# Cross-attention scores in two groups of 64 array rows, two head tiles per block, in a pre-LayerNorm decoder layer

## The chip, the core and the metric

The kernel runs on one core of one Trainium2 chip. The metric is device time in microseconds (us) of one execution: the median of three runs of the kernel before is 641.05 us. The profile is that of one further execution. Its engines are named as the profile names them: PE (TensorE matmuls), PEld (TensorE weight loads, which can lie under matmuls), DVE (VectorE), ACT (ScalarE), POOL (GpSimd) and SP (which issues the DMAs here).

## The reference

A decoder layer over x of 16 sequences x 128 positions x 256 channels, in float32:

```python
x = x + self_attention(layernorm(x))            # 8 heads of 64, rope, causal window of 64
x = x + cross_attention(layernorm(x), ctx)      # 16 heads of 64
x = x + ffn(layernorm(x))                       # 256 -> 1024, gelu, layernorm, 1024 -> 256, ternary weights

# cross_attention, for each of 16 sequences and 16 heads
scores = einsum('bhid,bhjd->bhij', qh, kh) / sqrt(64)
scores = where(tril, scores, -inf)
out    = einsum('bhij,bhjd->bhid', softmax(scores), vh)
```

## The kernel before

The 16 sequences go in 8 pairs ("groups" `G`; `NB` = 2 sequences in a group). Eight steps of self-attention come first (`a_step`, phase `A`), then eight of cross-attention (`b_step`, phase `X`). The feed-forward part (phase `C`) of group i-1 and of group i-2 is woven into cross step i, and so are the projections of group i+1. Steps 0, 1, 2 and 7 are written out, steps 3 to 6 are a loop (on VectorE and GpSimd step 6 is written out too). Each engine has its own program, written out by hand in the order in which it is to run, and runs it strictly in that order; semaphores tie the programs together. There is no scheduler: the sequence of calls in the four functions `b_step` (TensorE, ScalarE, VectorE, GpSimd) is the schedule.

A cross step handles 8 tiles of 4 heads (128 queries x 512 = 4 x 128 keys), tiles 0 to 3 for the first sequence of the pair, 4 to 7 for the second. A tile t passes through:

- `b_s` on TensorE, L383 and L386: the causal mask is written into the score bank `ps_s[t % 2]` by a bf16 product with the identity, then two float32 products add the scores. Two heads lie in one product: `q_t` holds head pairs on 128 partitions, and `k_t` holds each head's keys beside zeros (`[P, pair, NB, 2, P]`), so that 128 x 256 results come out of 128 array rows of which half meet zeros;
- `max_sub` on VectorE (L993, L999): row maximum and subtraction into `prob`, which frees the score bank (`subbed`);
- `exp` on ScalarE (L715), `row_sum` on VectorE (L1004, L1007), `p_norm` on GpSimd (L1282);
- `tr` on TensorE (L395): four transposes into the single bank `ps_t`, which `pt_copy` on ScalarE (L706) copies to `probT` before the next `tr` may start;
- for every two tiles (a pair w) `av` on TensorE (L408), 8 products with 64 output columns each into the upper or lower half of `ps_o`; then `o_hi` (ScalarE, L706) and `o_lo` (VectorE, L1011) split the result into two parts for `b_out` (L351 to L353, 24 products into `ps_x`).

The projections `b_q` and `b_k` (L351 to L353, four calls of 12 products of 256 columns each) and `b_v` (four calls of 6 products of 512 columns) and the feed-forward matmuls `c_fc` (L495, L496, 8 products a sequence) and `c_tr` (L505, 8 transposes) share the two banks `ps_p[0]` and `ps_p[1]`. Which copy must have emptied the bank is listed in `x_freed`; a `b_v` of the next group waits besides for the `c_gelu` of the bank (`g_ready`). `c_out` (L512, L513) and the LayerNorm transposes share `ps_x`, so `c_out` of the first sequence waits until VectorE's `x_lo` of phase C has read it. ScalarE needs the table of a function loaded before it uses it: a load stands wherever exp follows gelu or gelu follows exp.

Of the kernel before, what the change touches and what calls it, by code (L numbers as in the profile page):

```python
# [30 lines left out]
HD = 64  # L31
# [49 lines left out]
class AttentionPhase(Phase):  # L81
# [18 lines left out]
    def tile(self, t):  # L100

        raise NotImplementedError

    def pairs_of(self, b):

        return max(t for t in range(self.T) if self.tile(t)[0] == b) // 2 + 1
# [6 lines left out]
class SelfPhase(AttentionPhase):  # L113
# [6 lines left out]
    def tile(self, t):  # L120
        return t % NB, t // NB
# [9 lines left out]
class CrossPhase(AttentionPhase):  # L131
# [8 lines left out]
    def tile(self, t):  # L140
        return t // TH, t % TH
# [25 lines left out]
def decoder_program(nc, x_d, ctxT_d, wqkv_d, wout_d, wx_d, wfcT_d, wprojT_d, lnw_d, lnb_d, const_d, out_d):  # L167
    with ExitStack() as ctx:
# [62 lines left out]
        r_k = region(16384)  # L231
        k_t = sb("k_t", [P, H2 // 2, NB, 2, P], at=r_k)
# [112 lines left out]
        def _(pe):  # L345
# [33 lines left out]
            def scores(ph, i, t, mask):  # L379

                b, q = ph.tile(t)
                wait_if(pe, ph.subbed, i * ph.T + max(t - 1, 0))
                mm(ps_s[t % 2][:, :], ident_b[:, :], mask[:, :, :], start=True, stop=False)  # L383
                for s in range(2):
                    pair = 2 * q + s
                    last = mm(ps_s[t % 2][:, s * 2 * P:(s + 1) * 2 * P], q_t[:, pair, b * T:(b + 1) * T],  # L386
                              k_t[:, pair, b, :, :], start=False, stop=s == 1)
                last.then_inc(ph.s_ready, 1)

# [9 lines left out]
            def av(ph, i, w, v):  # L399

                pe.wait_ge(ph.pt_ready, i * ph.T + 2 * w + 2)
                wait_if(pe, ph.ol_ready, i * ph.W + max(w - 1, 0))
                for s in range(2):
                    t = 2 * w + s
                    b, q = ph.tile(t)
                    for h in range(TH):
                        head, col = q * TH + h, (2 * s + h // 2) * P
                        last = mm(ps_o[w % 2][HD * (h % 2):HD * (h % 2 + 1), col:col + P],  # L408
                                  v[:, b, head * HD:(head + 1) * HD], probT[:, t % 2, h * P:(h + 1) * P],
                                  start=True, stop=True)  # L410
                last.then_inc(ph.av_done, 1)

            def project_out(ph, i, b, wh, wl, nj):
                pe.wait_ge(ph.ol_ready, i * ph.W + ph.pairs_of(b))
# [24 lines left out]
            def a_s(i, t):  # L439
                pe.wait_ge(A.qk_ready, 4 * i + 2 * (t // NB) + 2)  # L440
                scores(A, i, t, mask_w)
# [35 lines left out]
            def b_s(i, t):  # L477
# [3 lines left out]
                scores(X, i, t, mask_c)  # L481
# [99 lines left out]
            pe.wait_ge(k_zeroed, 3)  # L581
# [17 lines left out]
            def b_step(i, n, m, mo):  # L599

                b_s(i, 0)
                b_s(i, 1)
# [4 lines left out]
                b_s(i, 2)  # L607
# [4 lines left out]
                b_s(i, 3)  # L612
# [3 lines left out]
                tr(X, i, 0)  # L616
                b_s(i, 4)
# [3 lines left out]
                b_s(i, 5)  # L621
# [7 lines left out]
                av(X, i, 0, vB)  # L629
                tr(X, i, 2)  # L630
                b_s(i, 6)
# [21 lines left out]
                av(X, i, 2, vB)  # L653
                tr(X, i, 6)
# [4 lines left out]
                else:  # L659
                    c_fc(m, 1, C.g_ready, 4 * m + 1)  # L660
                tr(X, i, 7)
                if n is not None and m is not None:
                    for s in range(2):
                        b_v(n, 0, s, (C.g_ready, 4 * m + 3))
                av(X, i, 3, vB)
                if n is not None:
                    for c in range(4):
                        b_q(n, c)
                if n is not None:
                    for c in range(4):  # L670
                        b_k(n, c)
# [32 lines left out]
        def _(act):  # L704
# [23 lines left out]
            def a_v(n, b):  # L728
                act.wait_ge(A.pj_ready, n * A.U + 4 + b + 1)
                if not (isinstance(n, int) and n == 0):  # L730
                    act.wait_ge(A.av_done, (n - 1) * A.W + A.pairs_of(b))
                copy(vA[:, b, :], ps_p[b][:, :]).then_inc(A.v_ready, 1)

            def a_place(n, c):
# [4 lines left out]
                for j in range(2):  # L739
                    pair = 2 * (c // 2) + j  # L740
                    for ab in range(2):
# [3 lines left out]
                        for h in range(2):  # L745
                            row, src = HD * ab + 32 * h, HD * j + 32 * h
                            last = copy(k_t[row:row + 32, pair, :, h, :],
# [56 lines left out]
            def b_v(n, b, s):  # L804
# [5 lines left out]
                else:  # L810
                    act.wait_ge(X.av_done, (n - 1) * X.W + X.pairs_of(b))
# [67 lines left out]
            def b_step(i, n, m, mo):  # L879
                exp(X, i, 0)  # L880
                exp(X, i, 1)
                exp(X, i, 2)
# [4 lines left out]
                pt_copy(X, i, 0)  # L887
                exp(X, i, 3)
                if n is not None:
                    ctx_hi(n)  # L890
                if mo is not None:
                    c_hi(mo, 0)
                if m is None:
                    abs_sum(0)
                exp(X, i, 4)
                pt_copy(X, i, 1)
                if m is not None:
                    x_hi(C, m)
# [545 lines left out]
```

## Time and profile before

| | |
|---|---|
| runs | 639.34, 641.05, 641.38 us; median 641.05 |
| profiled execution | 641.55 us, span of its instructions 639.8 us, mean granted clock 0.989 |
| PE busy | 577.1 us (90% of the span) |
| DVE, ACT, POOL busy | 455.8 (71%), 368.1 (58%), 256.3 us (40%) |
| cross steps 0 to 7 | from 216.75 to 609.7 us of the span |
| one of steps 2 to 6 | 51.1 to 51.3 us |

Busy time of PE counts overlapping matmuls once. A matmul shows a duration longer than its spacing, since it is pipelined: how long a run of matmuls holds TensorE is read from the chain of waits, where pieces stand end to end.

### The profile page before, as it was taken

How to read it: one execution, taken by the hardware profiler on the slowest of the kernel's cores; microseconds unless marked ns; L12 is line 12 of the kernel's file. 1: busy time of each engine (PE TensorE's matmuls, PEld its weight loads, DVE VectorE, ACT ScalarE, POOL GpSimd, SP SyncE). 2: the span in 40 equal slices, each digit the busy share in tenths (PEclk: the TensorE clock that was granted, in tenths of full speed). 3: DMA queues.
4: the chain of work that ended last, by engine and by line, in shares of the span. 5: the costliest groups of instructions: out<-in, count | busy, mean ns of one | idle time of the engine just before them, and what ended most of it. 6: DMA issues, size and time to landing. Idle time of an engine off the chain costs nothing.

```text
span 639.8 us, 12232 instructions
## 1 busy us (share of the span) xinstructions
PE 577.1 (90%) x4236; PEld 509.6 (80%) x4274; DVE 455.8 (71%) x925; ACT 368.1 (58%) x675; POOL 256.3 (40%) x248
## 2 busy tenths in 40 slices
PE   2789899899989979969999999999999999999975
PEld 2678778777877858958978978988988898898865
DVE  6887788789775686885498388388479569549645
ACT  3777977887885375246365456446535535635431
POOL 2674466457445250144044134224415414404420
PEclk9899999999999999989999999999999999999979
DMA  8111001000000310000000000000001000000000
GB/s 287 61 35 34 1 33 33 0 33 33 33 18 1 127 38 2 2 16 1 1 18 2 1 1 18 1 0 16 0 0 66 16 0 0 17 0 2 17 1 33
DMA packets 10847, 15.95 MB, mean 25 GB/s; under 512 B 704, under 2 KB 8640, under 8 KB 10816
## 3 DMA queue, kind: packets, MB, share of 16 engines
q1 hardware_dynamic: 10816, 15.54, 7.3%
q8 instruction: 19, 0.31, 0.2%
q14 instruction: 12, 0.10, 0.1%
HBM read 13.44 MB, written 2.10 MB: 24 GB/s over the span
## 4 chain that ended last, share of the span: by engine, by line
PE 72%; ACT 12%; issue 8%; DVE 6%; POOL 2%; DMA 0%; ACTq 0%; DVEq 0%; POOLq 0%
PE ps_s L386 10%; PE ps_p L351 10%; PE ps_p L353 9%; PE ps_p L352 9%; ACT k_t L706 7%; PE ps_t L395 6%; PE ps_o L408 6%; ACT q_t L706 3%; PE ps_x L351 2%; PE ps_x L353 2%; PE ps_x L352 2%; PE ps_p L495 2%; PE ps_p L496 2%; PE ps_x L512 2%; PE ps_x L513 2%
## 5 line engine op out<-in xcount | busy, mean ns | idle before, releaser
L1282 POOL TENSOR_TENSOR prob<-prob,rc 128x512 f32<-128x512 f32 x96 | 99.5, 1040 | 282.1 <-DVE rc L1007 282.0
L715 ACT ACTIVATE prob<-prob 128x512 f32<-128x512 f32 x96 | 59.7, 630 | 117.6 <-DVE prob L999 117.4
L386 PE MATMUL ps_s<-k_t,q_t 128*128 128x256 f32 x384 | 100.0, 383 | 5.0 <-ACT q_t L706 2.5
L993 DVE TENSOR_REDUCE mx<-ps_s 128x4 f32<-128x512 f32 x96 | 65.5, 682 | 34.6 <-PE ps_s L386 34.6
L386 PEld LDWEIGHTS ps_s<-k_t,q_t 128*128 128x128 f32 x384 | 74.6, 194 | 10.5 <-issue 0.3
L1004 DVE TENSOR_REDUCE sm<-prob 128x4 f32<-128x512 f32 x96 | 64.8, 675 | 15.1 <-ACT prob L715 15.1
L999 DVE TENSOR_TENSOR prob<-ps_s,mx 128x512 f32<-128x512 f32 x96 | 66.4, 691 | 6.3
L706 ACT ACTIVATE probT<-ps_t 128x512 f32<-128x512 f32 x96 | 56.9, 592 | 21.3 <-PE ps_t L395 21.0
L395 PE MATMUL ps_t<-const,prob 128*128 128x128 f32 x384 | 60.4, 280 | 5.3 <-ACT probT L706 3.2
L1092 DVE COPY k_t<-ps_p 64x512 f32<-64x512 f32 x32 | 22.1, 689 | 54.8 <-PE ps_p L353 54.2
L395 PEld LDWEIGHTS ps_t<-const,prob 128*128 128x128 f32 x384 | 43.4, 142 | 17.5 <-issue 8.1
L706 ACT ACTIVATE k_t<-ropec 32x256 f32<-32x256 f32 x128 | 52.9, 414 | 6.3 <-POOL ropec L1289 4.8
L1289 POOL TENSOR_TENSOR ropec<-ropec,ropes 128x256 f32<-128x256 f32 x64 | 47.4, 764 | 15.2 <-DVE ropes L1028 14.9
L408 PE MATMUL ps_o<-probT,vB 128*64 128x128 f32 x512 | 35.9, 283 | 15.4 <-issue 9.7
L408 PEld LDWEIGHTS ps_o<-probT,vB 128*64 128x64 f32 x512 | 28.2, 139 | 24.4 <-issue 18.3
L351 PE MATMUL ps_p<-xh,w1h 128*128 128x256 f32 x128 | 39.5, 309 | 2.3 <-DVE xl L987 1.5
L1011 DVE TENSOR_TENSOR ol<-ps_o,oh 128x512 fp32r<-128x512 f32 x48 | 32.8, 682 | 9.2 <-ACT oh L706 9.0
L1152 DVE BATCH_NORM_STATS2 gstats<-g 128x6 f32<-128x512 f32 x32 | 20.5, 683 | 23.9 <-ACT g L868 23.9
L351 PE MATMUL ps_x<-w,oh 128*128 128x256 f32 x128 | 37.5, 293 | 0.1
L1352 POOL TENSOR_TENSOR g<-g,lnw_bc 128x1024 f32<-128x1024 f32 x14 | 33.7, 2404 | 8.3 <-DVE g L1163 8.3
L351 PE MATMUL ps_p<-ch,w 128*128 128x256 f32 x128 | 36.9, 288 | 0.0
L352 PE MATMUL ps_p<-xl,w1h 128*128 128x256 f32 x128 | 36.7, 287 | 0.0
(140 smaller groups left out, 1671.1 us busy)
## 6 DMA issues: line engine op xcount, KB each, us to landing
stage<-wx SPq DMA_DIRECT2D x8, 512.0 KB, 3.3
craw<-ctxT SPq DMA_DIRECT2D x8, 256.0 KB, 2.5
out<-x_sb SPq DMA_DIRECT2D x8, 256.0 KB, 2.1
x_sb<-x SPq DMA_DIRECT2D x1, 1792.0 KB, 13.2
w1raw<-wqkv SPq DMA_DIRECT2D x3, 512.0 KB, 6.9
fraw<-wfcT SPq DMA_DIRECT2D x1, 1024.0 KB, 4.8
fraw<-wprojT SPq DMA_DIRECT2D x1, 1024.0 KB, 7.4
woraw<-wout SPq DMA_DIRECT2D x1, 512.0 KB, 8.6
```

Source lines behind the costliest of these rows:

```text
L351: mm(out, lh, rh, start=first, stop=False)
L352: mm(out, lh, rl, start=False, stop=False)
L353: return mm(out, ll, rh, start=False, stop=last)
L386: last = mm(ps_s[t % 2][:, s * 2 * P:(s + 1) * 2 * P], q_t[:, pair, b * T:(b + 1) * T], k_t[:, pair, b, :, :], start=False, stop=s == 1)
L395: last = nc.tensor.transpose(ps_t[:, h * P:(h + 1) * P], prob[:, t % 4, h * P:(h + 1) * P], ident)
L408: last = mm(ps_o[w % 2][HD * (h % 2):HD * (h % 2 + 1), col:col + P], v[:, b, head * HD:(head + 1) * HD], probT[:, t % 2, h * P:(h + 1) * P ...
L706: return nc.scalar.activation(out, in_, ACT.Copy)
L715: nc.scalar.activation(prob[:, t % 4, :], prob[:, t % 4, :], ACT.Exp, scale=SCALE).then_inc(ph.exped, 1)
L993: nc.vector.reduce_max(mx[:, t % 4, :], s, AX_X).then_inc(ph.maxed, 1)
L999: tt(prob[:, t % 4, :].rearrange("p (h k) -> p h k", h=TH), s, bcast(mx[:, t % 4, :], P), ALU.subtract).then_inc(ph.subbed, 1)
L1004: nc.vector.reduce_sum(sm[:, t % 4, :], prob[:, t % 4, :].rearrange("p (h k) -> p h k", h=TH), AX_X).then_inc(ph.summed, 1)
L1282: tt(p, p, bcast(rc[:, t % 4, :], P), ALU.mult).then_inc(ph.normed, 1)
```

## The change

The scores of the cross-attention are made for a block of two tiles at a time. `b_s(i, w)` writes the mask into both score banks, then issues eight products of 64 contraction rows x 128 x 128, head by head: the even head of a pair uses partitions 0 to 63 and bank `ps_s[0]`, the odd head partitions 64 to 127 and bank `ps_s[1]`. A tile therefore holds the even or the odd heads of four pairs, not four heads in a row. The zeros in `k_t` are no longer needed there: `k_t` becomes `[P, pair, GT]`, the evacuation `b_k` is one copy of 128 partitions where it was two of 64, and the two GpSimd memsets between the phases go. Self-attention keeps its way under the name `k_z`. The calls in all of the `b_step` functions but that of GpSimd are put in another order.

```diff
-            def b_s(i, t):
+            def b_s(i, w):
                 pe.wait_ge(X.q_ready, 4 * i + 4)
                 pe.wait_ge(X.ka_ready, 2 * i + 2)
                 pe.wait_ge(X.kd_ready, 2 * i + 2)
-                scores(X, i, t, mask_c)
+                wait_if(pe, X.subbed, i * T2 + 2 * w)
+                for h in range(2):
+                    mm(ps_s[h][:, :], ident_b[:, :], mask_c[:, :, :], start=True, stop=False)
+                for s in range(TH):
+                    b, pair = w // 2, 4 * (w % 2) + s
+                    for h in range(2):
+                        r = slice(HD * h, HD * h + HD)
+                        last = mm(ps_s[h][:, s * P:(s + 1) * P], q_t[r, pair, b * T:(b + 1) * T],
+                                  k_t[r, pair, b * T:(b + 1) * T], start=False, stop=s == TH - 1)
+                last.then_inc(X.s_ready, 2)
...
+                tr(X, i, 5)
+                if n is not None and m is not None:
+                    b_v(n, 0, 0, (C.g_ready, 4 * m + 3))
+                av(X, i, 2, vB)
+                if n is not None and m is not None:
+                    b_v(n, 0, 1, (C.g_ready, 4 * m + 3))
+                if n is not None:
+                    b_q(n, 0)
+                    b_q(n, 1)
+                tr(X, i, 6)
+                if n is not None:
+                    b_q(n, 2)
+                    b_q(n, 3)
                 tr(X, i, 7)
...
+                if n is not None:
+                    b_k(n, 0)
+                    b_k(n, 1)
                 av(X, i, 3, vB)
                 if n is not None:
...
+                    b_k(n, 2)
+                    b_k(n, 3)
...
-                for h in range(2):
-                    r = slice(HD * h, HD * h + HD)
-                    last = copy(k_t[r, 2 * c:2 * c + 2, :, h, :],
-                                ps_p[c % 2][r, :].rearrange("p (j b n) -> p j b n", j=2, b=NB))
-                last.then_inc(X.ka_ready, 1)
+                copy(k_t[:, 2 * c:2 * c + 2, :], ps_p[c % 2][:, :].rearrange("p (j n) -> p j n", j=2)
+                     ).then_inc(X.ka_ready, 1)
```

What the new sequence of calls makes of the programs is shown at three places of step 2; the loop has the same order. Line numbers are those of each kernel.

On TensorE, from the LayerNorm transposes of the feed-forward part (`fn`) to `av` of tiles 2 and 3; before (`...` stands for further alternations of L512 and L513, 16 products in all):

```order
L359 MATMUL ps_x<-const,fn 128x128 x4
L408 MATMUL ps_o<-probT,vB 64x128 x8
L395 MATMUL ps_t<-const,prob 128x128 x4
L383 MATMUL ps_s<-mask_c,ident_b 128x512
L386 MATMUL ps_s<-k_t,q_t 128x256 x2
L505 MATMUL ps_p<-const,g_78 128x128 x8
L395 MATMUL ps_t<-const,prob 128x128 x4
L383 MATMUL ps_s<-mask_c,ident_b 128x512
L386 MATMUL ps_s<-k_t,q_t 128x256 x2
L512 MATMUL ps_x<-wpj,hTh 128x256
...
L408 MATMUL ps_o<-probT,vB 64x128 x8
```

and now (L514 and L515 are `c_out`, L385 is `tr`, L395 is `av`, L476 and L481 are a block's masks and scores):

```order
L360 MATMUL ps_x<-const,fn 128x128 x4
L395 MATMUL ps_o<-probT,vB 64x128 x8
L476 MATMUL ps_s<-mask_c,ident_b 128x512 x2
L481 MATMUL ps_s<-k_t,q_t 128x128 x8
L514 MATMUL ps_x<-wpj,hTh 128x256
...
L385 MATMUL ps_t<-const,prob 128x128 x4
L507 MATMUL ps_p<-const,g_78 128x128 x8
L385 MATMUL ps_t<-const,prob 128x128 x4
L395 MATMUL ps_o<-probT,vB 64x128 x8
```

`c_out` has moved ahead of the third `tr`, and nothing stands any more between the fourth `tr` and the second `av`.

On ScalarE, around the two gelus (`g_77`, `g_78` are the two sequences' buffers); before:

```order
L706 ACTIVATE hTh<-ps_p 128x512 x2
L715 ACTIVATE prob<-prob 128x512
L706 ACTIVATE probT<-ps_t 128x512
L715 ACTIVATE prob<-prob 128x512
L706 ACTIVATE oh<-ps_o 128x512
L706 ACTIVATE probT<-ps_t 128x512 x2
L868 ACT_TABLE_LOAD
L868 ACTIVATE g_77<-ps_p 128x512 x2
L706 ACTIVATE oh<-ps_o 128x512
L706 ACTIVATE probT<-ps_t 128x512
L868 ACTIVATE g_78<-ps_p 128x512 x2
```

and now:

```order
L710 ACTIVATE hTh<-ps_p 128x512 x2
L719 ACTIVATE prob<-prob 128x512
L710 ACTIVATE probT<-ps_t 128x512
L710 ACTIVATE oh<-ps_o 128x512
L719 ACTIVATE prob<-prob 128x512
L869 ACT_TABLE_LOAD
L869 ACTIVATE g_77<-ps_p 128x512 x2
L710 ACTIVATE probT<-ps_t 128x512
L719 ACT_TABLE_LOAD
L719 ACTIVATE prob<-prob 128x512
L869 ACT_TABLE_LOAD
L869 ACTIVATE g_78<-ps_p 128x512 x2
```

The exp of tile 7 has moved between the two gelus, and with it two more table loads.

On ScalarE at the end of the step; before:

```order
L868 ACTIVATE g_78<-ps_p 128x512 x2
L706 ACTIVATE probT<-ps_t 128x512
L706 ACTIVATE vB<-ps_p 128x512 x2
L706 ACTIVATE oh<-ps_o 128x512
L706 ACTIVATE q_t<-ps_p 128x512 x4
L706 ACTIVATE k_t<-ps_p 64x4x128 x4
```

and now:

```order
L710 ACTIVATE vB<-ps_p 128x512
L710 ACTIVATE q_t<-ps_p 128x512 x2
L710 ACTIVATE probT<-ps_t 128x512
L710 ACTIVATE q_t<-ps_p 128x512 x2
L710 ACTIVATE probT<-ps_t 128x512
L710 ACTIVATE oh<-ps_o 128x512
L710 ACTIVATE k_t<-ps_p 128x512 x2
```

The copy of the last `av` (`oh`) now stands directly ahead of the copies of `b_k` 0 and 1 (`k_t`), behind those of `b_q`.

## Rows read from the trace of the kernel before

**Rows 1.** The page: busy time by engine; the chain that ended last, by engine.
```profile
PE 577.1 (90%) x4236; PEld 509.6 (80%) x4274; DVE 455.8 (71%) x925; ACT 368.1 (58%) x675; POOL 256.3 (40%) x248
PE 72%; ACT 12%; issue 8%; DVE 6%; POOL 2%; DMA 0%; ACTq 0%; DVEq 0%; POOLq 0%
```
**Rows 2.** Stretches: steps 0, 1 and 4 (start:end length, busy by engine, clock).
```profile
216.75:260.60 43.85, 37.75 (x286) 32.64 (x287) 34.62 (x64) 23.54 (x42) 10.15 (x10) 1.00 0.19 61
260.60:313.40 52.80, 47.77 (x343) 42.03 (x344) 33.19 (x73) 23.67 (x40) 17.24 (x15) 0.97 0.02 6
415.80:467.10 51.30, 49.72 (x375) 44.65 (x378) 35.59 (x77) 26.82 (x45) 18.54 (x16) 1.00 0.02 5
```
**Rows 3.** The chain that ended last, step 4: start us, us, what.
```profile
417.04 0.22 PE ps_s L383
417.26 0.86 PE ps_s L386 x4
418.24 0.12 PE ps_x L352
...
422.51 0.23 PE ps_p L353
...
428.77 0.44 PE ps_t L395 x4
...
430.73 1.39 issue
...
433.22 0.59 PE ps_t L395 x4
...
451.87 1.02 PE ps_o L408 x16
```
**Rows 4.** Groups by line: shapes, count, busy us, mean ns of one, idle before.
```profile
L386 PEld LDWEIGHTS ps_s<-k_t,q_t 128*128 128x128 f32 x384 | 74.6, 194 | 10.5 <-issue 0.3
L408 PEld LDWEIGHTS ps_o<-probT,vB 128*64 128x64 f32 x512 | 28.2, 139 | 24.4 <-issue 18.3
L1092 DVE COPY k_t<-ps_p 64x512 f32<-64x512 f32 x32 | 22.1, 689 | 54.8 <-PE ps_p L353 54.2
L868 ACT ACT_TABLE_LOAD x7 | 9.0, 1283 | 0.1
```
**Rows 5.** Timeline of VectorE, step 4: start us, us, instruction.
```profile
429.47 0.68 DVE L993 TENSOR_REDUCE mx<-ps_s 128x4 f32<-128x512 f32 x1
430.18 0.69 DVE L999 TENSOR_TENSOR prob<-ps_s,mx 128x512 f32<-128x512 f32 x1
430.79 0.68 DVE L1004 TENSOR_REDUCE sm<-prob 128x4 f32<-128x512 f32 x1
...
431.60 0.69 DVE L993 TENSOR_REDUCE mx<-ps_s 128x4 f32<-128x512 f32 x1
...
432.93 1.28 DVE L1169 TENSOR_TENSOR hTl<-ps_p,hTh 128x512 fp32r<-128x512 f32 x2
```
**Rows 6.** Timeline of ScalarE, step 4.
```profile
430.91 0.63 ACT L715 ACTIVATE prob<-prob 128x512 f32<-128x512 f32 x1 [1.26 <-DVE prob L999]
431.44 0.58 ACT L706 ACTIVATE probT<-ps_t 128x512 f32<-128x512 f32 x1
...
435.36 1.08 ACT L706 ACTIVATE hTh<-ps_p 128x512 fp32r<-128x512 f32 x2 [0.70 <-PE ps_p L505]
...
443.94 1.28 ACT L868 ACT_TABLE_LOAD   x1
445.23 1.09 ACT L868 ACTIVATE g<-ps_p 128x512 f32<-128x512 f32 x2
```
**Rows 7.** Timeline of PE at `av` 0 of steps 0 and 1, idle time in brackets.
```profile
230.28 0.99 PE L408 MATMUL ps_o<-probT,vB 128*64 128x128 f32 x14 [1.98 <-ACT probT L706]
276.81 0.87 PE L408 MATMUL ps_o<-probT,vB 128*64 128x128 f32 x6 [1.86 <-issue]
```
**Rows 8.** Stretch behind the second of these, columns as in group 2.
```profile
276.90:280.30 3.40, 3.18 (x21) 2.92 (x23) 2.07 (x5) 2.00 (x4) 2.81 (x3) 0.50 0.09 30
```

More of the change, by code:

```diff
@@ L98, in __init__, with products, blocks_of @@
         self.W = tiles // 2
-    def tile(self, t):
+    def products(self, w):
         raise NotImplementedError
-    def pairs_of(self, b):
-        return max(t for t in range(self.T) if self.tile(t)[0] == b) // 2 + 1
+    def blocks_of(self, b):
+        return max(w for w in range(self.W) if any(p[0] == b for p in self.products(w))) + 1
     def pair_heads(self, buf, w):
@@ L118, in __init__, with products @@
         self.qk_ready = sem(tag + "_qk_ready")
-    def tile(self, t):
-        return t % NB, t // NB
+    def products(self, w):
+        return [(b, w * TH + h, b, h, 2 * b + h // 2) for b in range(NB) for h in range(TH)]
     def pair_heads(self, buf, w):
@@ L138, in __init__, with products @@
         self.kd_ready = sem(tag + "_kd_ready")
-    def tile(self, t):
-        return t // TH, t % TH
+    def products(self, w):
+        return [(w // 2, 2 * (4 * (w % 2) + s) + h, h, s, s) for s in range(TH) for h in range(2)]
     def pair_heads(self, buf, w):
@@ L377, in _ @@
                        (X.ka_ready, 2, 1), (X.ka_ready, 2, 2), (X.kd_ready, 2, 1), (X.kd_ready, 2, 2)]
[L379 to L388, printed above, removed]
             def tr(ph, i, t):
@@ L402, in av @@
                 wait_if(pe, ph.ol_ready, i * ph.W + max(w - 1, 0))
[L403 to L410, printed above, removed]
+                for b, head, buf, h, col in ph.products(w):
+                    half = slice(HD * (head % 2), HD * (head % 2) + HD)
+                    last = mm(ps_o[w % 2][half, col * P:(col + 1) * P], v[:, b, head * HD:(head + 1) * HD],
+                              probT[:, buf, h * P:(h + 1) * P], start=True, stop=True)
                 last.then_inc(ph.av_done, 1)
             def project_out(ph, i, b, wh, wl, nj):
-                pe.wait_ge(ph.ol_ready, i * ph.W + ph.pairs_of(b))
+                pe.wait_ge(ph.ol_ready, i * ph.W + ph.blocks_of(b))
                 for j in range(nj):
@@ L440, in a_s @@
                 pe.wait_ge(A.qk_ready, 4 * i + 2 * (t // NB) + 2)
-                scores(A, i, t, mask_w)
+                wait_if(pe, A.subbed, i * T1 + max(t - 1, 0))
+                b, q = t % NB, t // NB
+                mm(ps_s[t % 2][:, :], ident_b[:, :], mask_w[:, :, :], start=True, stop=False)
+                for s in range(2):
+                    pair = 2 * q + s
+                    last = mm(ps_s[t % 2][:, s * 2 * P:(s + 1) * 2 * P], q_t[:, pair, b * T:(b + 1) * T],
+                              k_z[:, pair, b, :, :], start=False, stop=s == 1)
+                last.then_inc(A.s_ready, 1)
             def a_out(i, b):
@@ L629, in b_step @@
                 av(X, i, 0, vB)
+                b_s(i, 2)
+                if mo is not None:
+                    pe.wait_ge(C.xl_ready, m + 1)
+                    c_out(mo, 0, ps_x)
                 tr(X, i, 2)
-                b_s(i, 6)
                 if mo is not None:
@@ L746, in a_place @@
                             row, src = HD * ab + 32 * h, HD * j + 32 * h
-                            last = copy(k_t[row:row + 32, pair, :, h, :],
+                            last = copy(k_z[row:row + 32, pair, :, h, :],
                                         ropec[src:src + 32, c, ab, :].rearrange("p (b n) -> p b n", b=NB))
@@ L881, in b_step @@
                 exp(X, i, 1)
-                exp(X, i, 2)
                 b_v(i, 1, 0)
@@ L919, in b_step @@
                     c_gelu(m, 0)
-                o_hi(X, i, 2)
-                pt_copy(X, i, 6)
+                pt_copy(X, i, 4)
+                exp(X, i, 7)
                 if m is None:
+                    abs_sum(3)
                     b_v(n, 0, 1)
@@ L925, in b_step @@
                     c_gelu(m, 1)
-                pt_copy(X, i, 7)
+                pt_copy(X, i, 5)
                 if n is not None and m is not None:
                     b_v(n, 0, 0)
+                o_hi(X, i, 2)
+                if n is not None and m is not None:
                     b_v(n, 0, 1)
+                if n is not None:
+                    b_q(n, 0)
+                    b_q(n, 1)
+                pt_copy(X, i, 6)
+                if n is not None:
+                    b_q(n, 2)
+                    b_q(n, 3)
+                pt_copy(X, i, 7)
                 o_hi(X, i, 3)
-                if n is not None:
-                    for c in range(4):
-                        b_q(n, c)
                 if n is not None:
@@ L1224, in b_step @@
                     g_stats(m, 1)
+                if n2 is not None:
+                    x_stats(X, n2)
                 o_lo(X, i, 2)
@@ L1233, in b_step @@
                     ternarise(2)
-                if first:
                     ternarise(3)
```

110 lines of the change are left out of this document (38 added, 72 removed).

## The prediction

> **What bounds the kernel now.** The page comes first: TensorE is busy for 577.1 us, 90% of the span, and 72% of the chain that ended last lies on it [rows 1]. The stretches by step sharpen this: in a steady cross step (2 to 6) PE is busy 49.7 of 51.3 us, the next engine 35.6 [rows 2]. Then the chain within such a step: PE's pieces stand end to end, and there is one real wait, 1.39 us ahead of `av` 0 [rows 3]. A steady step is PE's work plus that wait, so what the change saves on PE shortens a step, but every new wait of PE lengthens it in full. The profiled execution took 641.55 us (span 639.8); I work out a difference and add it to the median of 641.05, 0.5 lower.
>
> **The score block.** Before, a tile costs a mask of 0.22 and four score instructions of 0.86 together, two tiles 2.16 us [rows 3]. A float32 product is two instructions. After, a block has two masks (0.44) and 8 products, 16 instructions with 128 moving columns. The trace has no row-tiled product. The nearest row is `av`: 16 float32 instructions of 128 moving columns in half-array tiles (halves of the columns there), 1.02 us [rows 3]. One such instruction alone takes 0.11, a quarter of four transposes at 0.44. Eight pairs that overlap would be 0.87, all 16 in a row 1.74. So `av` overlaps its pairs and pays 0.15 on top; the transposes right behind an `av` take 0.59 where others take 0.44, another 0.15 on leaving [rows 3]. I take the block like `av`: 0.44 + 0.15 + 0.87 + 0.15 = 1.6 us, a saving of 0.55 on a pair of tiles and 2.2 on a step. The lower bound without the two 0.15 is 1.3; the upper, without overlap, 2.5, which would be 0.3 dearer than before.
>
> Two rules bear on this. The rows show 0.15 us lost on each side of a tiled stretch. The Trainium skill (TensorEngine Tiling (Array Packing), Key Properties) says that a change of tiling mode drains TensorE; the trace agrees with 0.15 each way, so by that rule too a block comes out at 1.6. For weight loads the rows show 194 ns for 128 columns and 139 for 64, hidden in both cases [rows 4], and no row has two loads of 128 columns for one matmul time. The Trainium skill (TensorE: Matmul & The Clock Gate, LDWEIGHTS (loading the stationary operand)) says that a load's time goes by its columns and not its rows; as an estimate from that page 16 loads in a row would be 16 x 107 ns = 1.7 us and a block 2.4 or so, unless the two groups load at the same time.
>
> **Edits that I cost at nothing.** The evacuation of `b_k` becomes one copy for two of 689 ns [rows 4], on DVE and on ACT. On DVE it ends under `b_out`, 24 x 0.12 = 2.8 us of PE, which stands before the next scores; without that cover up to 1.4 us a step would be gained. The memsets ran on POOL between the phases, with `b_k` and `a_out` on PE meanwhile. Self-attention is the same.
>
> **The new order, followed through a steady step.** I put PE's calls end to end with the durations above (0.23 for each of the 12 products of two `b_v` and the 8 of a `c_fc`, 0.12 for those 256 columns wide, as in `b_out`, `b_q`, `b_k` and `c_out` [rows 3]) and follow the other engines at the spacing of their rows. On DVE the subtraction starts 0.71 behind the maximum, the next instruction 0.61 behind that; a `row_sum` occupies 0.8, a pair of `h_lo` 1.2 [rows 5]. On ACT the next instruction starts about 0.53 behind, an exp lasts 0.63, `pt_copy` 0.58, a table load 1.28 [rows 6]; PE starts 0.1 after a copy ends. Zero is the first mask of the step.
>
> - Block 0 ends at 1.5, `b_out` 4.5, two `b_v` 7.3, block 1 8.7; no wait.
> - `tr` 0 ends at 9.3, transposes of x 9.75, `c_tr` 10.6. ACT runs `x_hi` at 10.0, `pt_copy` 0 at 10.5: `tr` 1 waits until 11.1. The transposes of `fn` wait for DVE's `x_norm` until 12.0. On ACT `c_hi` (1.08) and exp 2 stand ahead of `pt_copy` 1, which ends at 13.1: `av` 0 starts at 13.2. **These three waits are 0.5 + 0.4 + 0.8 = 1.7 us**, where one of 1.39 was.
> - `av` 0 and block 2 end at 15.75. `c_out` now stands right behind and waits for DVE's `x_lo` of phase C, which comes after `x_lo` and `x_norm` (10.6), `max_sub` 3, `row_sum` 2, `h_lo` and `row_sum` 3: it ends at 16.7. **Wait 1.0.** `c_out` ends at 18.7.
> - `tr` 2 ends at 19.1, `c_tr` 20.0, `tr` 3 20.5. ACT: `pt_copy` 2 at 19.3, two `c_hi` from 19.8, exp 5 at 20.9, `pt_copy` 3 from 21.4 to 22.0. `av` 1 has nothing ahead of it any more but `tr` 3: **wait 1.6**. Before, a block and `c_out` lay between.
> - `av` 1 ends at 23.1, block 3 24.6, `c_out` 26.7, `c_fc` 28.5, `tr` 4 29.0, `c_fc` 30.9, `tr` 5 31.3. The next call, `b_v`, needs the bank that `c_gelu` 1 reads. ACT ends exp 6 at 26.9, its load at 28.2, the two gelus at 29.3, `pt_copy` 4 29.9, a load 31.1, exp 7 31.8, a load 33.1, a gelu 33.7. The bank was full at 30.2; two loads, the exp and `pt_copy` 4 keep it so. **Wait 2.4**; `b_v` starts at 33.8.
> - The two `b_v`, `av` 2, four `b_q`, `tr` 6 and 7 and two `b_k` follow without a wait, and `av` 3 ends at 48.0. `b_k` 2 needs the bank of `b_k` 0, whose copy on ACT stands behind `o_hi` 3, which waits for `av` 3: 0.3 to the end of `av`'s last product, 0.5 and 0.6 for the two copies, 0.1 back. **Wait 1.2 to 1.4**; `b_k` 2 starts at 49.4.
> - Two `b_k` end at 52.3, `b_out` at 55.1.
>
> That is 55.1 for 51.3: 3.8 us more. The account agrees: 2.2 saved on scores and the wait of 1.4 gone, 8.0 of waits new, of which 0.5 or so hides array changes that then cost nothing more.
>
> Step 1 lacks `c_tr` and `c_out` but has both extra loads (+2.5, from 52.8); step 0 has no gelu, but `tr` 3, `av` 1, the total of gamma and `b_k` 2 wait (+1.6, from 43.85) [rows 2]. In step 7 the gelu delay falls on `av` 2 (+4.0, with the wait of `av` 1). Sum: 1.6 + 2.5 + 5 x 3.8 + 4.0 = 27 us.
>
> **The clock.** After an idle time of 1.86 us ahead of `av` 0 in step 1 the granted clock was 0.50 (1.2 GHz) for 3.4 us [rows 7, 8], which costs half of that, 1.7 us of work; after 1.98 us in step 0 it stayed at 1.00. Some eight new waits are of this size or longer; were half followed by such a stretch, it would be 4 x 1.7 = 6.8, of which a part falls into waits. I take 5; bounds 0 and 14.
>
> **Forecast: 641.05 + 27 + 5 = 673 us.**
>
> **Rivals.**
> - The two row groups do not overlap, so the change does not do what it says: a block costs 2.5, 0.87 more than I took. Blocks 0, 1 and 3 hand it on, block 2 hides in `c_out`'s wait of 1.0: 2.6 a step, 8 x 2.6 = 21, 694 us. For it speaks that no row shows two row groups at once; against, that column halves overlap.
> - Faster: TensorE, not ScalarE, is late at the bank of `c_gelu` 1 and at the other waits, because ScalarE has 26.8 of 51.3 us in use [rows 2] and its order has room. Then only the work counts: 2.2 x 8 = 18 saved, 623 us. It decides at `b_v`: ACT would have to be through gelu 1 by 31.3 instead of 33.7, so the two loads of 1283 ns [rows 4] would have to run beside other work. The rows show each gelu start only as its load ends (443.94 + 1.28, 445.23) [rows 6].
> - Smaller loss: the waits overlap the late blocks better than I followed, or one of the three long ones (1.6, 2.4, 1.3 over some seven steps) is not there: about 10 us less, 660, without a half clock 655.
>
> **Chances.** A loss of the forecast kind, with the smaller one in it (650 to 682): 0.70; no overlap (682 to 705): 0.13; a loss under 650: 0.04; within 0.3%, some 1.9 us, about what a measurement of this kernel can tell from no change: 0.04; faster: 0.09. Slower together 0.87. From 650 to 694 lie 0.70 and most of the 0.13, 8 in 10.
>
> **What would show it.** Right: the 16 score instructions start in pairs 0.11 apart, a block holds PE for about 1.6; a steady step takes 55 us or a little more, with PE idle ahead of `b_v` 0 of the next group (2.4, released by the gelu), `av` 1 (1.6, by `probT`), `b_k` 2 (1.3, by `k_t`) and `c_out` 0 (1.0, by `fl`); 27 table loads between exp and gelu instead of 13, each still 1.28. Wrong: score instructions 0.11 apart one by one; a step under 51 us; PE reaching `b_v` after the gelu. The prediction fails altogether if ScalarE's loads or copies are not what PE waits for.

## The result, and the profile after

The changed kernel takes 681.59 us (median of 4 runs, 678.81 to 682.55) against 641.21 for the kernel before on the same chip: ratio 1.062, 95% interval 1.057 to 1.067, 40.4 us slower. The profiled execution has a span of 680.2 us. The page first, busy time and then the chain that ended last:

```profile
PE 579.5 (85%) x4530; PEld 495.5 (73%) x4530; DVE 451.8 (66%) x909; ACT 373.8 (55%) x673; POOL 248.7 (37%) x246
PE 59%; ACT 17%; issue 11%; DVE 10%; POOL 1%; DMA 1%; ACTq 1%; SPq 0%; DVEq 0%
```

TensorE is as busy as in [rows 1] (577.1 us), but its share of the chain fell from 72% to 59%, and ScalarE's rose to 17%: TensorE now waits for other engines. The stretches of steps 0, 1, 4, 5 and of step 7 with what follows, and one of 3.4 us inside step 4 (columns as in [rows 2]: start:end, length, busy by engine, mean granted clock):

```profile
215.39:262.86 47.47, 39.09 (x321) 32.26 (x319) 34.60 (x62) 21.88 (x40) 10.62 (x10) 0.93 0.17 56
262.86:321.34 58.48, 48.45 (x379) 40.42 (x377) 32.60 (x70) 24.60 (x40) 16.70 (x15) 0.94 0.02 5
435.57:492.78 57.21, 50.26 (x410) 43.07 (x409) 36.41 (x75) 27.80 (x45) 18.05 (x16) 0.97 0.01 5
492.78:548.61 55.83, 48.88 (x411) 42.13 (x409) 36.36 (x75) 27.82 (x45) 17.99 (x16) 1.00 0.07 23
605.78:680.20 74.42, 56.17 (x438) 47.24 (x436) 47.35 (x98) 28.48 (x47) 20.26 (x19) 0.95 0.04 12
471.01:474.42 3.41, 3.41 (x20) 2.41 (x19) 3.09 (x13) 1.19 (x2) 0.31 (x1) 0.50 0.00 0
```

A steady step took 51.30 us [rows 2]. Step 5 takes 4.5 more at a clock of 1.00 throughout; step 4 takes another 1.4 and holds a stretch at 0.50. Steps 2, 3 and 6 are like step 4 (56.9 to 57.4). The waits of TensorE in step 4 (the name is what waited, behind the arrow who released it; us in total, times, longest):

```profile
PE ps_p L352 <- ACT g L869: 2.3, 1, 2.3
PE ps_o L395 <- ACT probT L710: 1.3, 1, 1.3
PE ps_p L352 <- ACT k_t L710: 1.2, 1, 1.2
PE ps_x L514 <- DVE fl L990: 1.1, 1, 1.1
PE ps_t L385 <- ACT probT L710: 0.5, 1, 0.5
PE ps_o L395 <- issue: 0.4, 1, 0.4
PE ps_x L360 <- DVE fn L984: 0.3, 1, 0.3
```

In this order: `b_v` 0 of the next group, `av` 1, `b_k` 2, `c_out` 0, `tr` 1, `av` 0, the transposes of fn. The view counts from the modelled end of the matmul ahead. Counted from when the matmul ahead gives way to the next, each is some 0.16 longer, 8.1 together. The chain of step 4 before held a single wait, of 1.39 [rows 3]. ScalarE's timeline ahead of the longest one:

```profile
462.25 0.63 ACT L719 ACTIVATE prob<-prob 128x512 f32<-128x512 f32 x1 [2.48 <-DVE prob L1002]
462.90 1.28 ACT L869 ACT_TABLE_LOAD   x1
464.19 1.14 ACT L869 ACTIVATE g<-ps_p 128x512 f32<-128x512 f32 x2
465.23 0.59 ACT L710 ACTIVATE probT<-ps_t 128x512 f32<-128x512 f32 x1
465.84 1.28 ACT L719 ACT_TABLE_LOAD   x1
467.14 0.63 ACT L719 ACTIVATE prob<-prob 128x512 f32<-128x512 f32 x1
467.78 1.28 ACT L869 ACT_TABLE_LOAD   x1
469.08 1.09 ACT L869 ACTIVATE g<-ps_p 128x512 f32<-128x512 f32 x2
```

`c_fc` had filled both banks by 467.0, yet the second gelu starts at 469.08: exp 7 stands between the gelus, with a load on either side. The block itself, TensorE's timeline at block 0 of step 4:

```profile
435.57 0.60 PE L476 MATMUL ps_s<-mask_c,ident_b 128*128 128x512 bf16 x2
436.11 1.16 PE L481 MATMUL ps_s<-k_t,q_t 64*128 64x128 f32 x16
437.20 0.39 PE L352 MATMUL ps_x<-w,oh 128*128 128x256 f32 x1
437.42 0.28 PE L353 MATMUL ps_x<-w,oh 128*128 128x256 f32 x1
```

From the first mask to the first `b_out` product the block takes 1.63 us. That product then holds TensorE for 0.22 (437.20 to 437.42) where the others hold it for 0.12, and this 0.10 belongs to the block too: 1.73. Two tiles took 2.16, with a first product of 0.12 behind them [rows 3]. Counted alike, the saving is 0.43 us a block, 1.7 a step. (The expectations below take 0.53, 2.16 less 1.63, which leaves the first product out.) So the change does what it says, and the order around it loses more than it gains.

### The profile page after: what moved, and what is told of

It is laid out like the page before. It is cut to its first block, busy times and chain, and to the rows that moved or that the text cites. A ratio compares the mean times of both kernels' runs of the same rounds, so it can differ in the third digit from the quotient of the medians.

```text
span 680.2 us, 12709 instructions
## 1 busy us (share of the span) xinstructions
PE 579.5 (85%) x4530; PEld 495.5 (73%) x4530; DVE 451.8 (66%) x909; ACT 373.8 (55%) x673; POOL 248.7 (37%) x246
## 4 chain that ended last, share of the span: by engine, by line
PE 59%; ACT 17%; issue 11%; DVE 10%; POOL 1%; DMA 1%; ACTq 1%; SPq 0%; DVEq 0%
PE ps_p L352 10%; PE ps_p L354 8%; PE ps_p L353 8%; ACT k_z L710 6%; PE ps_o L395 6%; PE ps_t L385 4%; PE ps_s L481 4%; ACT q_t L710 3%; PE ps_x L352 3%; PE ps_x L354 2%; PE ps_x L353 2%; DVE mx L996 2%; ACT L869 2%; PE ps_s L476 2%; PE ps_s L432 2%
## 5 line engine op out<-in xcount | busy, mean ns | idle before, releaser
L385 PE MATMUL ps_t<-const,prob 128*128 128x128 f32 x384 | 59.4, 277 | 12.2 <-ACT probT L710 9.9
L710 ACT ACTIVATE probT<-ps_t 128x512 f32<-128x512 f32 x96 | 57.4, 598 | 22.4 <-PE ps_t L385 22.0
L385 PEld LDWEIGHTS ps_t<-const,prob 128*128 128x128 f32 x384 | 43.4, 141 | 23.9 <-issue 12.2
L710 ACT ACTIVATE k_z<-ropec 32x256 f32<-32x256 f32 x128 | 52.9, 413 | 5.7 <-POOL ropec L1288 4.1
L395 PE MATMUL ps_o<-probT,vB 128*64 128x128 f32 x512 | 40.1, 305 | 17.9 <-ACT probT L710 15.3
L710 ACT ACTIVATE oh<-ps_o 128x512 fp32r<-128x512 f32 x48 | 28.6, 596 | 48.1 <-PE ps_o L395 47.9
L395 PEld LDWEIGHTS ps_o<-probT,vB 128*64 128x64 f32 x512 | 31.7, 153 | 26.7 <-ACT probT L710 17.2
L481 PEld LDWEIGHTS ps_s<-k_t,q_t 64*128 64x128 f32 x512 | 32.4, 194 | 14.4 <-issue 14.4
L352 PE MATMUL ps_p<-w,ch 128*128 128x512 f32 x64 | 28.8, 451 | 13.8 <-ACT g L869 9.2
L481 PE MATMUL ps_s<-k_t,q_t 64*128 64x128 f32 x512 | 38.6, 292 | 0.0
L354 PE MATMUL ps_p<-xh,w1l 128*128 128x256 f32 x128 | 36.8, 287 | 0.0
```

What stands on the lines that cost most here:

```text
L352: mm(out, lh, rh, start=first, stop=False)
L354: return mm(out, ll, rh, start=False, stop=last)
L385: last = nc.tensor.transpose(ps_t[:, h * P:(h + 1) * P], prob[:, t % 4, h * P:(h + 1) * P], ident)
L395: last = mm(ps_o[w % 2][half, col * P:(col + 1) * P], v[:, b, head * HD:(head + 1) * HD], probT[:, buf, h * P:(h + 1) * P], start=True, st ...
L481: last = mm(ps_s[h][:, s * P:(s + 1) * P], q_t[r, pair, b * T:(b + 1) * T], k_t[r, pair, b * T:(b + 1) * T], start=False, stop=s == TH - 1)
L710: return nc.scalar.activation(out, in_, ACT.Copy)
```

## The experiments

The theory: row groups save 0.43 us a block, and the new order costs several times that in waits, some of which bring a stretch at half clock with them. The main rival: the row-tiled block is itself dear, or the other engines are the bound in any order. Differences are to the kernel before as run beside each (medians of 640.35, 640.15 and 639.87 us); the changed kernel stands at +40.4.

**exp 7 ahead of both gelus.**

```diff
                 exp(X, i, 6)
+                exp(X, i, 7)
...
                     c_gelu(m, 0)
                 pt_copy(X, i, 4)
-                exp(X, i, 7)
```

> The changed kernel with exp 7 ahead of c_gelu 0 on ScalarE, so that a step has two table loads instead of four. Theory (TensorE waits 2.5 us ahead of b_v 0 for the bank of c_gelu 1 because of the two extra loads): that wait shrinks to under 0.8, but c_gelu 0 starts 1.3 later (exp 7, then its load), so the second c_fc waits 1.2 for a bank that it had free; net 1.2 us a step, 8 in all: 673. If the half-clock stretch after b_v belongs to the one wait of 2.5 us, splitting it in two also removes five stretches of 3.4 us, 1.7 us each: 665. Rival 1 (the loads are hidden, the bank is late for another reason): 681, with the wait still 2.5. Rival 2 (the half-clock stretches follow the idle time of the whole step, not one wait): 673 with seven stretches left.

Measured 669.24 us, +28.9, ratio 1.045 (1.042 to 1.048). The stretch of step 4:

```profile
432.00:486.54 54.54, 48.87 (x411) 42.12 (x409) 36.30 (x75) 25.28 (x43) 17.99 (x16) 1.00 0.01 5
```

and, of TensorE's waits in it, the one that the changed kernel doesn't have:

```profile
PE ps_p L497 <- ACT g L869: 1.0, 1, 1.0
```

The wait ahead of `b_v` 0 is gone, the one ahead of the second `c_fc` has come, and a step is 1.29 shorter than step 5 above, as expected (1.2). Rival 1 falls. Steps 2 to 6 hold no half-clock stretch any more, which speaks against rival 2; step 0 became 2.3 longer, with 10.2 us at half clock where the changed kernel has 6.8, and the total lies between 673 and 665.

**k_t copies ahead of o_hi 3.**

```diff
                 pt_copy(X, i, 7)
-                o_hi(X, i, 3)
                 if n is not None:
                     b_k(n, 0)
                     b_k(n, 1)
+                o_hi(X, i, 3)
```

> The changed kernel with ScalarE's copies of b_k 0 and 1 ahead of o_hi 3. Theory (the wait of 1.36 us ahead of b_k 2 is the copy of b_k 0 queued behind o_hi 3, which waits for av 3): the wait goes, seven times 1.34 = 9 us: 672; the half-clock stretches stay, since the wait of 2.5 us ahead of b_v stays. Rival (b_k 2 waits for something else, such as the drain after the half-array av 3, or the gain is waited away at the next step's start because the k_t copies on VectorE come last): 680 to 682.

Measured 671.08 us, +30.7, ratio 1.048 (1.045 to 1.051): 9.7 less, near the 9 expected. The wait ahead of `b_k` 2 is gone and its rival with it: a step is 1.3 shorter than step 5 above. But the stretches, which were to stay, mostly went, so the agreement of the totals is partly luck: through the clock steps 2 to 6 are another 4 us shorter together, and step 7 became 1.3 longer. TensorE's timeline at the first `b_v` 0 product of steps 2 and 3, the idle time ahead of it in brackets (for step 2 the view gives no releaser):

```profile
352.96 0.53 PE L352 MATMUL ps_p<-w,ch 128*128 128x512 f32 x1 [2.29 <-issue]
409.02 0.50 PE L352 MATMUL ps_p<-w,ch 128*128 128x512 f32 x1 [2.29 <-ACT g L869]
```

and the stretches of 3.4 us behind these:

```profile
353.20:356.60 3.40, 3.40 (x16) 2.40 (x17) 2.96 (x8) 1.24 (x3) 0.32 (x1) 0.50 0.00 0
409.02:412.40 3.38, 3.38 (x25) 2.57 (x26) 2.67 (x7) 2.12 (x4) 0.60 (x2) 1.00 0.02 5
```

The same wait of 2.29 us is followed by a clock of 0.50 in step 2 and of 1.00 in step 3 (and 4 to 6). So this idle time does not decide the clock alone.

**The wait of b_v 0 filled with work.**

```diff
+                    pe.wait_ge(X.subbed, i * T2 + 8)
+                    for _ in range(9):
+                        mm(ps_s[0][:, :], ident_b[:, :], mask_c[:, :, :], start=True, stop=True)
                     b_v(n, 0, 0, (C.g_ready, 4 * m + 3))
```

> The changed kernel with nine mask products of 0.22 us, whose result nothing reads, in the wait of 2.5 us ahead of b_v 0 (work added, none removed). Theory (the half-clock stretch of 3.4 us that follows is brought on by this one idle time): the granted clock stays at 1.00 there, some five stretches go, 5 x 1.7 = 8 us less although TensorE does more: 673. Rival 1 (the clock follows something else than this wait): 681 to 683, stretches unchanged. Rival 2 (the added work delays b_v): 684 or more.

Measured 676.53 us, +36.2, ratio 1.057 (1.054 to 1.060): 4 us less with more work on TensorE, though the interval overlaps that of the changed kernel (1.057 to 1.067), so the total alone shows little. The steps show it: 2 to 6 all run at 1.00 and are 5.9 us shorter together, step 4 takes 55.80, as long as step 5 above. So the theory holds in kind. In size it gave half of the 8, since four stretches went and not five, each worth 1.1 to 1.5, and steps 0 and 7 became 1.5 and 1.4 longer.

**Scores by full rows in the changed order.**

```diff
-                        last = mm(ps_s[h][:, s * P:(s + 1) * P], q_t[r, pair, b * T:(b + 1) * T],
-                                  k_t[r, pair, b * T:(b + 1) * T], start=False, stop=s == TH - 1)
+                        last = mm(ps_s[h][:, s * 2 * P:(s + 1) * 2 * P], q_t[:, pair, b * T:(b + 1) * T],
+                                  k_t[:, pair, b, :, :], start=False, stop=s == 1)
```

> The changed kernel's order, but the scores as before: four products of 128 array rows and 256 columns with the zero-padded k_t, in the same place and still two tiles per block. Theory (row groups save 0.53 us a block, 2.16 against 1.63, and the order causes the whole loss): blocks 0, 1 and 3 pass it on, block 2 hides in the wait of 1.2 ahead of c_out 0: 3 x 0.53 x 8 = 13 us more: 694 (689 to 700). So the new order alone costs some 53 us over the kernel before. Rival (the row-tiled block does not pay, its loads and array changes eat the gain): 678 to 683.

Measured 701.03 us, +60.7, ratio 1.092 (1.089 to 1.096). The stretch of step 4:

```profile
450.40:508.25 57.85, 50.98 (x378) 44.56 (x377) 37.75 (x77) 29.03 (x47) 18.00 (x16) 1.00 0.01 5
```

the second product behind its block 0, and its wait ahead of `b_k` 2:

```profile
452.69 0.28 PE L353 MATMUL ps_x<-w,oh 128*128 128x256 f32 x1
PE ps_p L352 <- ACT k_t L710: 1.8, 1, 1.8
```

To the start of the second `b_out` product a block takes 2.29 (450.40 to 452.69), with row groups 1.85 (435.57 to 437.42): 0.44 more. A step is 2.0 longer, not 1.6: 1.3 to 1.4 from three blocks, and 0.6 from a term that I had not expected here, the copy of `b_k` 0 in two parts, which stands on the path in this order. The total lies just above the 689 to 700 expected: in the profiled execution steps 0, 1 and 2, which hold more half clock than with row groups, are 5.0, 3.6 and 3.7 longer. The rival (678 to 683) is out.

**One row group after the other.**

```diff
-                for s in range(TH):
-                    b, pair = w // 2, 4 * (w % 2) + s
-                    for h in range(2):
+                for h in range(2):
+                    for s in range(TH):
+                        b, pair = w // 2, 4 * (w % 2) + s
```

> The changed kernel with the eight score products of a block in another order: the four of the upper 64 array rows first, then the four of the lower, instead of in turn. Theory (the pairs 0.11 apart come from two products that run in different row groups at the same time): the overlap is lost, a block is 0.87 longer (2.5 instead of 1.63), and blocks 0, 1 and 3 pass it on, block 2 hides in the wait of 1.2 ahead of c_out 0: 3 x 0.87 x 8 = 21 us more: 702 (695 to 706). Rival (a product of 64 rows is itself twice as fast as one of 128 rows, so the order doesn't matter): 681.

Measured 696.82 us, +56.7, ratio 1.089 (1.086 to 1.092), 16 more than the changed kernel. Block 0 of step 4:

```profile
442.11 1.71 PE L481 MATMUL ps_s<-k_t,q_t 64*128 64x128 f32 x16
443.75 0.38 PE L352 MATMUL ps_x<-w,oh 128*128 128x256 f32 x1
443.97 0.28 PE L353 MATMUL ps_x<-w,oh 128*128 128x256 f32 x1
```

and slices of 0.11 us of L481 alone (start:end length, PE busy and in brackets the instructions under way, the same for PEld, clock), first in the middle of the changed kernel's block, then early and in the middle of this one:

```profile
436.56:436.67 0.11, 0.11 (x8) 0.11 (x6) 1.00 0.00 0
442.44:442.55 0.11, 0.11 (x4) 0.11 (x2) 1.00 0.00 0
442.89:443.00 0.11, 0.11 (x7) 0.11 (x5) 1.00 0.00 0
```

The 16 instructions take 1.71 us instead of 1.16, so the order matters and the rival is out. The block is 0.54 longer, not 0.87, because this order does not take the whole overlap away: in the middle of the block nearly as many instructions are under way (7) as in turn (8). Within a group they start 0.11 apart; the second group starts 0.55 behind the first, whose last instruction starts 0.88 behind its first. To the second `b_out` product the block takes 2.39 (441.58 to 443.97), 0.10 more than with full rows (2.29). So row groups pay only as far as they overlap. A block without any overlap was not run.

**The same instructions in an order made from these waits.** TensorE's part, from `b_v` on; ScalarE and VectorE follow as the expectation says:

```diff
+                tr(X, i, 0)
                 b_s(i, 1)
-                tr(X, i, 0)
...
-                tr(X, i, 1)
-                if m is not None:
...
+                tr(X, i, 1)
+                if mo is not None:
+                    c_tr(mo, 0, X.v_ready, 4 * i + 3)
                 pe.wait_ge(X.v_ready, 4 * i + 4)
                 av(X, i, 0, vB)
+                if m is not None:
...
+                    ln_transposes(C, m)
                 b_s(i, 2)
+                tr(X, i, 2)
...
                     c_out(mo, 0, ps_x)
-                tr(X, i, 2)
+                tr(X, i, 3)
                 if mo is not None:
                     c_tr(mo, 1, C.hl_ready, 4 * mo + 1)
-                tr(X, i, 3)
                 av(X, i, 1, vB)
                 b_s(i, 3)
```

> The changed kernel's instructions in an order made from the waits that its trace shows. TensorE: tr 0 ahead of block 1, c_tr 0 behind tr 1, the transposes of fn behind av 0, tr 2 ahead of c_out 0 and tr 3 behind it, c_tr 1 between tr 3 and av 1, c_fc 0 ahead of c_out 1. ScalarE: pt_copy ahead of c_hi, both gelus ahead of exp 7 (two table loads a step), k_t copies ahead of o_hi 3. VectorE in step with them. Theory (the loss of the change is the order alone): a steady step is the 47.7 us of work of the changed one's 55.8 (its waits add up to 8.1) and some 1.3 of waits left, 49.0, no idle time over 1 us and so no half-clock stretch in a steady step; 6.8 x 7 + 12 less than 681: 622 to 630, faster than the kernel before (640). Rival 1 (other engines, ScalarE or VectorE, are the bound when TensorE is not kept waiting by the order): over 640. Rival 2 (the work of 47.7 is drawn out by array changes, more of them now): 632 to 640.

Measured 628.86 us, 11.3 less than before, ratio 0.982 (0.980 to 0.985): this version beats both. The stretch of step 4:

```profile
408.41:457.89 49.48, 48.41 (x411) 42.26 (x409) 35.67 (x75) 25.37 (x43) 18.27 (x16) 1.00 0.02 5
```

and all waits of TensorE left in it:

```profile
PE ps_s L476 <- DVE prob L1002: 0.7, 1, 0.7
PE ps_t L385 <- POOL prob L1281: 0.2, 1, 0.2
PE ps_x L514 <- DVE fl L990: 0.2, 1, 0.2
```

Seven waits of 7.1 us became three of 1.1, and steps 2 to 6 run at 1.00. So the other engines are not the bound, and both rivals are out.

**The same order with full rows** (the edit of the run with full rows, on top of the one before).

> The order of the run before this one, but the scores by four products of 128 rows and 256 columns, with the zero-padded k_t and its copies in two parts. Theory (row groups save 0.53 us a block, and with no wait to hide in, nearly all of it counts): 3 to 4 blocks x 0.53 = 1.6 to 2.1 a step, 8 steps: 13 to 17 us more than e6_order, about 640. Rival (with the better order the blocks are off the path, or the two kinds cost the same): within 3 us of e6_order.

Measured 645.53 us, +5.4, ratio 1.009 (1.006 to 1.011), 16.7 more than with row groups, within the 13 to 17 expected:

```profile
417.27:468.37 51.10, 50.31 (x379) 44.81 (x377) 36.99 (x77) 26.52 (x45) 18.25 (x16) 1.00 0.02 5
```

A steady step is 1.6 longer, 8 us for the five. Of the rest, step 1 is 3.5 longer, with a stretch at half clock that it lacks with row groups, and the part ahead of step 0 is 1.5 longer, with the longer memset of the zero-padded keys (its lines stand further below).

**Row groups in the order of before**, the blocks where tiles 0, 2, 4 and 6 stood:

```diff
                 b_s(i, 0)
-                b_s(i, 1)
...
-                b_s(i, 2)
+                b_s(i, 1)
...
-                b_s(i, 4)
+                b_s(i, 2)
...
-                b_s(i, 6)
+                b_s(i, 3)
```

> The scores by row groups in blocks of two tiles, with the orders of ScalarE and VectorE of the kernel before, and TensorE's too, except that the blocks stand where tiles 0, 2, 4 and 6 stood. Theory (a block needs both score banks free at once, where a tile needed one, so the two tiles that used to go alternately wait for each other, and the gain is used up there): 2.1 us a step saved, a new wait of about 1.6 ahead of block 2 (for max_sub 3) and about 1.1 ahead of tr 5, so a step about as long as before, 51 to 52: 638 to 648. Rival (the old order takes the blocks as they come, the reordering alone was the mistake): 2.1 x 8 = 17 less than the kernel before: 620 to 628.

Measured 639.24 us, no change (ratio 0.999, 0.997 to 1.001). The stretches of steps 4 and 0:

```profile
420.07:470.94 50.87, 48.30 (x411) 41.98 (x409) 34.15 (x75) 25.52 (x43) 18.55 (x16) 1.00 0.02 5
215.75:265.81 50.06, 41.35 (x321) 34.27 (x319) 34.11 (x62) 22.67 (x40) 10.18 (x10) 0.86 0.16 53
```

and TensorE's waits in step 4:

```profile
PE ps_s L476 <- DVE prob L993: 1.1, 1, 1.1
PE ps_o L395 <- issue: 1.0, 1, 1.0
PE ps_t L385 <- ACT probT L703: 0.4, 1, 0.4
```

The new wait ahead of block 2 is there, for the subtraction that frees the second score bank; the wait expected ahead of `tr` 5 is 0.4 and not 1.1. TensorE's waits in the step are 1.1 us more than the 1.4 before, and of the 1.7 that four blocks save a steady step gains 0.4. Step 0 waits for the same bank ahead of block 1:

```profile
220.44 1.01 PE L476 MATMUL ps_s<-mask_c,ident_b 128*128 128x512 bf16 x2 [3.00 <-DVE prob L993]
```

It is 6 us longer than in [rows 2], with 13.7 us at half clock where before had none. That is in the profiled execution, which at 643.49 us is the longest of twelve; what step 0 costs in one of the median's 639.24 is not shown. So the blocks did need another order, though not that one.

**exp 7 back between the gelus, in the better order.**

```diff
                 pt_copy(X, i, 4)
+                exp(X, i, 7)
...
                 pt_copy(X, i, 5)
-                exp(X, i, 7)
```

> e6_order with one edit on ScalarE: exp 7 goes back between the two gelus, as the changed kernel has it, so that a step has four table loads instead of two. Theory (the two loads and the exp stand on the path as soon as nothing else is late): the bank of c_gelu 1 comes free 2 x 1.28 + 0.6 later, b_v 0 waits some 2.6 us as in the changed kernel, 7 x 2.6 = 18: 647, and more if half-clock stretches follow, up to 655. Rival (the better order leaves room that takes the loads up): within 4 us of e6_order, 626 to 633.

Measured 655.70 us, +15.8, ratio 1.024 (1.020 to 1.027), 27 more than the better order for one moved line, and just above the 655 that was the most expected. The stretch of step 5:

```profile
470.74:522.72 51.98, 48.67 (x410) 42.28 (x409) 35.72 (x75) 28.01 (x45) 18.29 (x16) 1.00 0.07 25
```

and the wait that is back in it:

```profile
PE ps_p L352 <- ACT g L868: 2.2, 1, 2.2
```

A step without a half-clock stretch is 2.5 longer, as expected; steps 2 and 4 take 53.2 to 53.5 with such a stretch. Seven times 2.5 make 18 of the 27. The profiled execution is one of the two shortest, 20 us longer than that of the better order; that the rest of the 27 is half clock too fits the lower mean clock of the longer executions, but is not shown.

Medians by order and by the kind of score product, in us:

| | order of before | changed order | better order |
|---|---|---|---|
| full rows | 641 (before) | 701 | 646 |
| row groups | 639 | 682 (the change) | 629 |

Full rows in the order of before go tile by tile; the others go by blocks. Row groups save 17 to 20 us in the two orders made for blocks, with what comes along (`k_t` copied in one part, fewer zeros to write), and nothing in the old one; the changed order costs 53 to 56 over the better one with either kind.

The half-clock stretches of steps 2 to 6, over all profiled executions: five kernels (the changed one, and those with `k_t` copies ahead of o_hi 3, full rows in the changed order, one row group after the other, exp 7 back between the gelus) have an idle time of 2.2 to 2.3 us ahead of `b_v` 0 in each of these steps, and 10 of their 25 steps hold a stretch at 0.50. In the six others no idle time of TensorE in steps 2 to 6 is over 1.4, and none of the 30 steps holds one.

## Why the prediction was right, and where its sizes were off

The forecast was 673 us, 32 more than before; measured are 40.4 more, inside the range. The time alone decides little: 681.59 stands at the upper edge of the band for a loss of the forecast kind (650 to 682), and two of the four executions lie beyond it, where the rival without overlap begins. The trace decides. By the forecast's own steps:

- **The block, mis-sized**: forecast 1.6, measured 1.73 (0.45 for the masks, 1.28 for the rest). In turn, the products start in pairs 0.11 apart, as forecast, but for the first gap, which is 0.21 (436.11 to 436.32; the eighth pair starts at 437.00). With 0.08 ahead of the first pair, entering costs 0.18; 0.09 behind the last pair and 0.10 on the first product behind make 0.19 for leaving. I had put 0.15 on either side. That TensorE drains at a change of tiling mode is what the Trainium skill says (TensorEngine Tiling (Array Packing), Key Properties); the trace agrees, with 0.18 and 0.19 here. The Trainium skill's rule on weight loads (TensorE: Matmul & The Clock Gate, LDWEIGHTS (loading the stationary operand)) gave an estimate of 1.7 us for 16 loads in a row. The changed kernel's 16 instructions take 1.16 with their loads: in turn, two row groups do load and multiply at once.
- **No overlap** was priced at 21 us. The run by group takes away a good half of the overlap: its second group starts 0.55 behind the first, and would start an estimated 0.99 behind (eight instructions, 0.11 apart, the first 0.10 longer) if it waited for the first to end. It costs 16.
- **The waits**: all seven are where they were forecast, the four long ones with the releasers that were named. Counted as the forecast counts them they are 1.7 (forecast 1.7) up to `av` 0, then 1.2 (1.0), 1.4 (1.6), 2.5 (2.4) and 1.35 (1.2 to 1.4). There are 28 table loads in the whole trace and 14 before, each of 1.28; that is 27 and 13 without the first.
- **The faster rival** fell on the point it named: ScalarE starts gelu 1 at 469.08, 2.1 behind the end of `c_fc`. That TensorE could run without the waits was right in itself: the better order shows it.
- **The steady step, mis-sized**: 55.1 was forecast and 55.8 measured at full clock. Four blocks at 0.13 over the forecast make up to 0.5 of it, the waits 0.1, and the first product behind the wait of `b_v` 0, which holds TensorE 0.34 instead of 0.23, another 0.1. Together that is the 0.7. With the steps of before at 51.2 in the mean, not 51.3, five steps give 4 us.
- **The clock, mis-sized**: 5 us were taken, from four new stretches. Four of the five steady steps hold a stretch at 0.50 and are 1.1 to 1.5 longer than step 5, 5.3 together. Step 1 has 6.8 us at half clock where it had 3.4, and step 0 6.8 where it had none (0.94 and 0.93 of the rows above), which costs 1.7 and up to 3.4. That is 7 to 10 us. Steps 0 and 1 came out at +3.6 and +5.7 for the 1.6 and 2.5 forecast: the clock can account for all of the 2.0 in step 0 and for 1.7 of the 3.2 in step 1; the other 1.5 is open.
- **Step 7**: +4.1, forecast +4.0.
- **Self-attention, put at nothing**: step 0 starts 1.4 earlier. GpSimd's first memset, of the zero-padded keys, now covers the pairs of self-attention alone and is half as long, and VectorE's first normalisation beside it takes 2.17 us instead of 3.88. TensorE's first transposes, which wait for it, start at 8.06 instead of 9.74. Both runs with full rows, which have the long memset again, start step 0 at 216.9 and 217.4; all with row groups start it between 214.9 and 215.8.

The lines of the last point, before:

```profile
5.62 3.51 POOL L1301 MEMSET k_t<- 128x4096 f32 x1
5.71 3.88 DVE L981 TENSOR_SCALAR xn<-x_sb,x_mv,x_rstd 128x256 f32<-128x256 f32 x2 [0.90 <-POOL x_rstd L1277]
```

and now:

```profile
5.65 1.80 POOL L1300 MEMSET k_z<- 128x2048 f32 x1
5.74 2.17 DVE L984 TENSOR_SCALAR xn<-x_sb,x_mv,x_rstd 128x256 f32<-128x256 f32 x2 [0.89 <-POOL x_rstd L1276]
```

The sum of the miss: steps 0 and 1 5.2 over, the steady steps 9.4 over (5.3 clock, 4.1 work), less the 5 that stood for the clock, less 1.4 at the start: 8 of the 8.6. The earlier start, which nothing in the forecast covers, offsets part of the misses, so part of the closeness is luck; the path by which the time is lost is not.

## What to carry to other kernels

Price a new order by who frees each bank: a bank that an activation frees is as late as the table loads queued ahead of that activation, and one exp between two gelus cost 27 us here, some 18 of them by the wait itself. A cheaper instruction that needs two buffers at once pays only in an order made for it: in the old one it was worth nothing. Count its price from the first mask to the second product behind it, since part of the price stands in the first. Where TensorE stops once a pass of a loop for as long as here (2.2 to 2.3 us), add the half-clock stretches as a term of their own: in steps 2 to 6 here each is worth 1.1 to 1.5 us, and 10 of 25 such passes held one.

## What the runs showed of the hardware that was not expected

- Two groups of 64 rows overlap even when they are not issued in turn: with eight float32 instructions of one group ahead of eight of the other, the second group started 0.55 us behind the first. The 16 took 1.71, in turn 1.16.
- Going into row groups cost 0.18 us here and coming out of them 0.19, about half of it on the first instruction of the new kind, which held TensorE 0.10 longer than the next.
- Waits of equal length ahead of the same instruction (2.29 us) were followed by 3.4 us at 0.50 in one step and by full clock in the next. What else decides was not settled.
- Added work shortened the steps: with nine products of 0.22 us a step that nothing reads, steps 2 to 6 lost their half-clock stretches and 5.9 us together.
- A memset on GpSimd drew out VectorE's work beside it: the same two instructions took 3.88 us beside a memset of 3.51 and 2.17 beside one of 1.80.
